# Scores of two half-groups of heads in one step, alternating between the lower and upper 64 partitions

## The chip, the cores and the metric

The kernel runs on one core of a Trainium2 chip. The metric is the device time of one execution in microseconds (us), as the median of several runs. TensorE (PE in the views, its weight loads PEld) multiplies matrices into eight PSUM banks; VectorE (DVE), ScalarE (ACT) and GpSimd (POOL) work element by element, and SyncE (SP) issues the transfers. Each engine takes its own instructions in program order, and the engines wait for each other by semaphores.

## The reference

The input x has 16 batch rows of 128 positions and 256 features. First comes a gated cross-attention of 16 heads of 16 features. Then come six layers, each an attention part and a feed-forward part, and at the end a gated sum. The attention part of a layer is what the change touches; cut to that, it reads:

```
qkv = shift_tokens(x) @ Wqkv                 # 256 -> 3 x 1024, 16 heads of 64
q, k = l2norm(q) * qs, l2norm(k) * ksc       # then rotated by position
sim = q @ k.T * 8, masked outside a band of 64 positions
out = softmax(sim) @ v                       # per head
x = out @ Wo + x
```

## The kernel before, in words

In a layer's attention part the work is cut into 32 units: one batch row (128 positions) and 8 of its 16 heads each. Per unit, the projections of q, k and v for units ahead are products with the layer's weights in two parts (steps Q, K and C, L320 to L322). VectorE multiplies q and k by the rotation tables and sums their squares (L1044 to L1053, method rotate), GpSimd adds the two halves of the rotation and scales by the inverse norm (L1232 to L1240). TensorE transposes four pairs of heads at a time (steps B0 for q and B1 for k, L642), and ScalarE copies the result to qkT (L850). In qkT the 64 features of one head of a pair lie in partitions 0 to 63, those of the other in partitions 64 to 127.

Scores are made in two steps per unit, S0 for the four heads in the lower 64 partitions and S1 for the four in the upper ones. Each step first writes the band mask into its own bank (bank 2 or 3) with one product of 512 columns (L611), and then adds four products over 64 partitions (L616). Each float32 product is two weight loads and two matmul instructions in the trace. Its last product tells VectorE (semaphore s_mm), which takes the maximum (L1075) and subtracts it (L1078). ScalarE takes the exponential (L829), TensorE transposes the probabilities (steps T0 and T1, L659), ScalarE copies them (L861), and TensorE multiplies them with the values (V0 and V1, L666). VectorE divides by the sums (L1093, L1096). In the next unit TensorE transposes the outputs (step O, L650), ScalarE writes their high part (L856) and VectorE the low part (L1088). Every fourth unit adds the product with the output weights (W0, W1), and in every odd unit VectorE prepares the input of a later batch row (step X, L1027 to L1031).

The order of the steps is written out by hand, one list per engine, and is followed in each unit:

```
PERIOD = ["N0", "S0", "O", "S1", "M0", "Q", "B0", "T0", "K", "B1", "V0", "T1", "W0", "R0", "C", "V1", "W1"]

DVE_PERIOD = ["N0", "S0", "O", "S1", "Q", "M0", "X", "V0", "K", "R0", "V1", "N2", "W1"]
ACT_PERIOD = ["O", "S0", "Q", "S1", "B0", "T0", "M0", "K", "T1", "B1", "C", "N1"]
```

Step O waits for the normalised outputs of the unit before (o_norm). Step V0 waits for the copied probabilities (t_copied). The product of step V1 waits until VectorE has read that of V0, which uses the same bank. Step B1 waits until ScalarE has copied what B0 wrote, which is in the same bank too. The transposes of the outputs and of the probabilities share bank 5.

Of the kernel before, what the change touches and what calls it, by code (L numbers as in the profile page):

```python
# [7 lines left out]
P = 128  # L8
# [8 lines left out]
BATCH, SEQ, DIM = 16, 128, 256  # L17
# [3 lines left out]
DEPTH, HEADS, DH = 6, 16, 64  # L21
# [10 lines left out]
GROUP = 4  # L32
# [19 lines left out]

PERIOD = ["N0", "S0", "O", "S1", "M0", "Q", "B0", "T0", "K", "B1", "V0", "T1", "W0", "R0", "C", "V1", "W1"]

DVE_PERIOD = ["N0", "S0", "O", "S1", "Q", "M0", "X", "V0", "K", "R0", "V1", "N2", "W1"]
ACT_PERIOD = ["O", "S0", "Q", "S1", "B0", "T0", "M0", "K", "T1", "B1", "C", "N1"]
# [8 lines left out]
def build(nc, x, ctx_1024, mask, g_xattn, g_ffn, Wq, bq, Wk, bk, Wv, bv, Wo, bo,  # L67
          Wqkv, q_scale, k_scale, Wout, ln_g, ln_b, W1, b1, W2, b2, rope, band, eye, out):
    with ExitStack() as stack:
        def sb(name, shape, dt=F32):  # L70
            return stack.enter_context(nc.sbuf_tensor(name, shape, dt))

        def sem(name):
            return stack.enter_context(nc.semaphore(name))

        bank = [stack.enter_context(nc.psum_tensor(f"bank{i}", [P, CH], F32)) for i in range(8)]
# [19 lines left out]
        ident_bf = sb("ident_bf", [P, P], BF16)  # L96
        band_f = sb("band_f", [P, P])
        band_bf = sb("band_bf", [P, P], BF16)
# [14 lines left out]
        def part(n):  # L113
            a = offset[0]
            offset[0] += n
            assert offset[0] <= work.shape[1], offset[0]
            return work[:, a:a + n]
# [10 lines left out]
        qkT = part(2 * CH).rearrange("p (s n) -> p s n", s=2)  # L128
# [77 lines left out]
        s_mm, s_max, s_sub, s_exp = sem("scores_done"), sem("max_ready"), sem("scores_minus_max"), sem("probs_ready")  # L206
# [19 lines left out]
        def primed(n):  # L226

            return n + 1
# [89 lines left out]
        def three(pe, out_ap, lhs, rhs, first, last):  # L318

            pe.matmul(out_ap, lhs(0), rhs(0), start=first, stop=False)  # L320
            pe.matmul(out_ap, lhs(0), rhs(1), start=False, stop=False)  # L321
            return pe.matmul(out_ap, lhs(1), rhs(0), start=False, stop=last)  # L322
# [44 lines left out]
        def BATCH_OF(unit, pair):  # L367


            if isinstance(pair, int):  # L370
                return unit // 2
            return pair * 2 + unit // 2 - 2

        def in_period(u, order=PERIOD):

            here = {"S": 0 <= u < UNITS, "T": 0 <= u < UNITS, "V": 0 <= u < UNITS, "Q": u + 2 < UNITS,
                    "K": u + 2 < UNITS, "B": 0 <= u + 1 < UNITS, "C": 0 <= u + 1 < UNITS, "O": u >= 1,
                    "W": u >= 4 and u % 4 == 0, "X": u % 2 == 1 and u + 3 < UNITS,
                    "M": u == UNITS - 1, "R": u == UNITS - 1, "N": u == UNITS}
            return [(step[0], int(step[1:] or 0)) for step in order if here[step[0]]]  # L380
# [115 lines left out]
        def _(pe):  # L496
# [93 lines left out]
            def chunk(bank_out, par, col):  # L590
                for k in range(KC):
                    ins = three(pe, bank_out, lambda s: xs[:, par, s, k, :], lambda s: wqkv[:, s, k, col:col + CH],
                                k == 0, k == KC - 1)
                return ins
# [8 lines left out]
            def period(u, g, layer, pair):  # L603

                odd = u % 2
                for kind, e in in_period(u):
                    if kind == "S":
                        pe.wait_ge(b_copied, primed(g * 2 + 2))
                        pe.wait_ge(s_sub, primed(g * 2))
                        b = bank[2 + e]  # L610
                        pe.matmul(b[:, :], ident_bf[:, :], band_bf[:, None, :].to_broadcast([P, GROUP, SEQ]),  # L611
                                  start=True, stop=True)
                        r = slice(DH * e, DH * e + DH)
                        for i in range(GROUP):
                            cols = slice(i * P, (i + 1) * P)
                            ins = pe.matmul(b[:, cols], qkT[r, 0, cols], qkT[r, 1, cols], start=False, stop=True,  # L616
                                            skip_group_check=True)
                        ins.then_inc(s_mm, 1)
                    elif kind in "QK":
                        n = "QK".index(kind)  # L620
                        if u == -2:
                            continue
                        nxt = g + 2 if u >= 0 else g + 1
                        if n == 0:
                            pe.wait_ge(xs_ready, primed(layer * BATCH + BATCH_OF(u + 2, pair) + 1))
                            pe.wait_ge(rotated, primed(nxt * 2))
                        else:
                            pe.wait_ge(v_copied, primed(nxt - 1))
                        chunk(bank[(3 * u + n) % 2][:, :], ((u + 2) // 2) % 2, n * INNER + odd * CH).then_inc(qk_mm, 1)
                    elif kind == "C":  # L630
                        nxt = g + 1 if u >= 0 else g

                        pe.wait_ge(rotated, primed(nxt * 2 + (3 if u + 2 < UNITS else 2)))
                        chunk(bank[3 * u % 2][:, :], ((u + 1) // 2) % 2, 2 * INNER + (1 - odd) * CH).then_inc(val_mm, 1)
                    elif kind == "B":
                        nxt = g + 1 if u >= 0 else g
                        pe.wait_ge(qk_ready, primed(nxt * 2 + e + 1))
                        pe.wait_ge(b_copied, primed(nxt * 2 + e))
                        if u == -1:
                            pe.wait_ge(f_added, primed(layer * 4))  # L640
                        for j in range(4):
                            ins = pe.transpose(bank[4][:, j * P:(j + 1) * P], qkr[:, e, j * P:(j + 1) * P], ident[:, :])  # L642
                        ins.then_inc(b_mm, 1)
                    elif kind == "O":

                        pe.wait_ge(o_norm, primed(g * 2))
                        pe.wait_ge(t_copied, primed(g * 2))
                        for i in range(4):
                            h = HPC * (1 - odd) + 2 * i
                            ins = pe.transpose(bank[5][:, i * P:(i + 1) * P], outs[:, h:h + 2, :], ident[:, :])  # L650
                        ins.then_inc(o_mm, 1)
                    elif kind == "T":
                        pe.wait_ge(s_exp, primed(g * 2 + e + 1))
                        if e == 0:
                            pe.wait_ge(o_lo, primed(g))
                        else:
                            pe.wait_ge(t_copied, primed(g * 2 + 1))
                        for i in range(GROUP):
                            ins = pe.transpose(bank[5][:, i * P:(i + 1) * P], probs[:, e, i * P:(i + 1) * P], ident[:, :])  # L659
                        ins.then_inc(t_mm, 1)  # L660
                    elif kind == "V":
                        pe.wait_ge(t_copied, primed(g * 2 + e + 1))
                        pe.wait_ge(v_copied, primed(g + 1))
                        pe.wait_ge(o_norm, primed(g * 2 + e))
                        for i in range(GROUP):
                            ins = pe.matmul(bank[6][:, i * VA:(i + 1) * VA], probsT[:, e, i * P:(i + 1) * P],  # L666
                                            vals[:, HPC * odd + 2 * i + e, :], start=True, stop=True)
                        ins.then_inc(v_mm, 1)
                    elif kind == "W":
                        gp = layer * (BATCH // 2) + (pair - 1 if u < UNITS else pair)  # L670
                        if e == 0:
                            pe.wait_ge(o_lo, primed(gp * 4 + 4))
                            pe.wait_ge(x_added, primed(gp))
                        for c in range(OC):
                            ins = three(pe, bank[7][:, e * 2 * SEQ:(e + 1) * 2 * SEQ], lambda s: wout[:, s, c, e * P:(e + 1) * P],
                                        lambda s: oT[:, s, c, :], c == 0, c == OC - 1)
                        ins.then_inc(w_mm, 1)

                    elif kind in "MRN":
                        ffn_norm[kind](e, layer * 4, 0)  # L680

            run_periods = periods(pe, period, lambda layer: arrive(pe))

            def m_step(k, gt, t):
# [76 lines left out]
            with pe.Fori(0, BATCH // 4) as two_:  # L761
                for par in range(2):
                    pe.wait_ge(fin_copied, primed(two_ * 2 + par + 1))
                    pe.wait_ge(fin_ok, primed(two_ * 2))
                    for b in range(2):
                        for c in range(KC):
                            ins = pe.transpose(bank[par][:, b * DIM + c * P:b * DIM + (c + 1) * P],
                                               x_cols[:, par, c, b * P:(b + 1) * P], ident[:, :])
# [527 lines left out]
```

## Time and profile before

| what | value |
|---|---|
| timed runs | 3628.51 us median of 3 (3625.45 to 3632.04) |
| span of the profiled execution, first to last instruction | 3621.4 us |
| TensorE, matmul | 3462.4 us busy, 96% of the span |
| TensorE, weight loads | 2926.8 us, 81% |
| VectorE | 2565.4 us, 71% |
| ScalarE | 1545.6 us, 43% |
| GpSimd | 1561.7 us, 43% |

The profiled execution has no time of its own beside its span; the timed runs lie 4 to 11 us above that span, which is what surrounds the first and the last instruction. Matmuls are pipelined and their ends are modelled, so a busy TensorE may still have room between its instructions.

### The profile page before, as it was taken

To read this page: it belongs to the slowest core of one execution; us is meant where nothing else is said; L and a number is where in the kernel's file an instruction comes from. 1 tells how busy PE (TensorE), PEld (TensorE's weight loads), DVE (VectorE), ACT (ScalarE), POOL (GpSimd) and SP (SyncE) were. 2 spreads that over 40 slices of the span, in tenths; PEclk is the share of its full clock that TensorE was granted. 3 is DMA by queue.
4 is the path that set the end of the run, shared out by engine and by line. 5 is a ranking of instruction groups with operands and counts; after the bars stand their busy time and mean duration, and the time that the engine had idled before them with its cause. 6 is when DMAs were issued, how large, how long until landed. Compare 5 with 4: busy or idle time off the path is not lost.

```text
span 3621.4 us, 64786 instructions
## 1 busy us (share of the span) xinstructions
PE 3462.4 (96%) x21404; PEld 2926.8 (81%) x21404; DVE 2565.4 (71%) x5217; ACT 1545.6 (43%) x2756; POOL 1561.7 (43%) x1213
## 2 busy tenths in 40 slices
PE   6999899999999999999999999999999999999998
PEld 5888688887788887788887888887888877888876
DVE  3554887765887756878756877856877856877755
ACT  3433444444444434444444444434444434444443
POOL 0000666630666630666620766611666612666610
PEclk8887899999999999999999999999999999999998
DMA  2000100001000001000001000000000001000001
GB/s 66 30 24 28 37 1 0 0 14 35 24 0 0 0 14 42 17 0 0 0 21 36 17 0 0 0 25 32 17 0 0 0 25 32 16 0 0 0 31 64
DMA packets 63187, 58.74 MB, mean 16 GB/s; under 512 B 29892, under 2 KB 54592, under 8 KB 63040
## 3 DMA queue, kind: packets, MB, share of 16 engines
q1 hardware_dynamic: 63040, 56.88, 5.3%
q8 instruction: 80, 1.31, 0.1%
q14 instruction: 67, 0.55, 0.0%
HBM read 52.67 MB, written 4.19 MB: 16 GB/s over the span
## 4 chain that ended last, share of the span: by engine, by line
PE 75%; DVE 17%; issue 5%; ACT 2%; POOL 1%; DVEq 0%; DMA 0%; POOLq 0%; SPq 0%; ACTq 0%
PE bank L320 14%; PE bank L322 13%; PE bank L321 13%; PE bank L616 9%; PE bank L666 5%; DVE work L1044 4%; PE bank L650 3%; DVE work L1046 3%; DVE work L1049 3%; PE bank L659 3%; PE bank L642 3%; DVE work L1053 2%; PE bank L517 2%; PE bank L611 2%; PE bank L559 2%
## 5 line engine op out<-in xcount | busy, mean ns | idle before, releaser
L1232 POOL TENSOR_TENSOR work<-work 128x512 f32<-128x512 f32 x384 | 487.8, 1270 | 987.6 <-DVE work L1046 985.2
L1236 POOL TENSOR_TENSOR work<-work,half 128x8 f32<-128x8 f32 x384 | 644.1, 1677 | 29.2
L320 PE MATMUL bank<-wqkv,xs 128*128 128x512 f32 x1156 | 507.3, 439 | 16.5 <-DVE work L1046 11.5
L322 PE MATMUL bank<-wqkv,xs 128*128 128x512 f32 x1156 | 458.7, 397 | 0.0
L616 PEld LDWEIGHTS bank<-work 64*128 64x128 f32 x3072 | 370.1, 187 | 109.4 <-issue 109.4
L321 PE MATMUL bank<-wqkv,xs 128*128 128x512 f32 x1156 | 456.3, 395 | 0.0
L616 PE MATMUL bank<-work 64*128 64x128 f32 x3072 | 443.7, 285 | 0.0
L1240 POOL TENSOR_TENSOR work<-work 128x512 f32<-128x512 f32 x384 | 400.6, 1043 | 30.1
L666 PEld LDWEIGHTS bank<-work 128*128 128x128 f32 x3072 | 394.1, 194 | 23.5 <-issue 7.4
L666 PE MATMUL bank<-work 128*128 128x65 f32 x3072 | 393.4, 272 | 5.2 <-ACT work L861 5.2
L1044 DVE TENSOR_TENSOR work<-bank,rope_q 128x256 f32<-128x256 f32 x772 | 289.5, 416 | 130.5 <-ACT work L837 110.4
L856 ACT CAST parts<-bank 128x512 fp32r<-128x512 f32 x192 | 112.4, 585 | 580.2 <-PE bank L650 580.2
L837 ACT ACTIVATE work<-bank 128x512 f32<-128x512 f32 x372 | 222.1, 597 | 285.8 <-PE bank L322 285.8
L320 PE MATMUL bank<-parts,w 128*128 128x512 f32 (+2 forms) x816 | 334.3, 410 | 0.0
L322 PE MATMUL bank<-parts,w 128*128 128x512 f32 (+2 forms) x816 | 318.6, 390 | 0.0
L321 PE MATMUL bank<-parts,w 128*128 128x512 f32 (+2 forms) x816 | 317.8, 389 | 0.0
L861 ACT COPY work<-bank 128x512 f32<-128x512 f32 x384 | 227.0, 591 | 206.7 <-PE bank L659 206.7
L1075 DVE TENSOR_REDUCE work<-bank 128x4 f32<-128x512 f32 x384 | 263.0, 685 | 48.8 <-PE bank L616 41.6
L829 ACT ACTIVATE work<-work 128x512 f32<-128x512 f32 x384 | 241.2, 628 | 101.2 <-DVE work L1078 99.0
L1255 POOL TENSOR_TENSOR work<-work,half 128x4 f32<-128x4 f32 x24 | 24.2, 1007 | 594.9 <-DVE work L1126 594.9
L1078 DVE TENSOR_TENSOR work<-bank,work 128x512 f32<-128x512 f32 x384 | 265.5, 691 | 21.2
L320 PEld LDWEIGHTS bank<-wqkv,xs 128*128 128x128 f32 x1156 | 220.3, 191 | 67.1 <-DVE work L1046 14.1
(135 smaller groups left out, 6974.5 us busy)
## 6 DMA issues: line engine op xcount, KB each, us to landing
work<-in_L_ffn_Wqkv_dram SPq DMA_DIRECT2D x42, 512.0 KB, 3.6
work<-in_L_ffn_W_dram SPq DMA_DIRECT2D x24, 341.0 KB, 3.2
work<-in_L_ffn_Wo_dram SPq DMA_DIRECT2D x14, 512.0 KB, 3.4
work<-in_x_dram SPq DMA_DIRECT2D x32, 128.0 KB, 2.1
work<-in_L_ffn_W_dram SPq DMA_DIRECT2D x6, 512.0 KB
work<-in_ctx_dram SPq DMA_DIRECT2D x16, 128.0 KB, 2.1
x_after_xattn<-work SPq DMA_DIRECT2D x16, 128.0 KB, 1.9
work<-x_after_xattn SPq DMA_DIRECT2D x8, 256.0 KB, 2.8
```

The costliest lines, as they stand in the source:

```text
L320: pe.matmul(out_ap, lhs(0), rhs(0), start=first, stop=False)
L321: pe.matmul(out_ap, lhs(0), rhs(1), start=False, stop=False)
L322: return pe.matmul(out_ap, lhs(1), rhs(0), start=False, stop=last)
L616: ins = pe.matmul(b[:, cols], qkT[r, 0, cols], qkT[r, 1, cols], start=False, stop=True, skip_group_check=True)
L666: ins = pe.matmul(bank[6][:, i * VA:(i + 1) * VA], probsT[:, e, i * P:(i + 1) * P], vals[:, HPC * odd + 2 * i + e, :], start=True, stop=True)
L829: nc.scalar.activation(probs[:, e, :], probs[:, e, :], ACT.Exp, scale=8.0).then_inc(s_exp, 1)
L1044: nc.vector.tensor_tensor(d2[:, :, a:a + HALF], src[:, :, b:b + HALF], sin[:, None, a:a + HALF].to_broadcast([P, HPC, HALF]), ALU.mult)
L1075: nc.vector.tensor_reduce(smax[:, e, :], s3, AX_X, ALU.max).then_inc(s_max, 1)
L1078: nc.vector.tensor_tensor(probs[:, e, :].rearrange("p (h t) -> p h t", h=GROUP), s3, smax[:, e, :, None].to_broadcast([P, GROUP, SEQ]), AL ...
L1232: nc.gpsimd.tensor_tensor(qkr[:, n, :], m1[:, n, :], m2[:, n, :], ALU.add).then_inc(rope_sum, 1)
L1236: nc.gpsimd.tensor_tensor(rnorm[:, n, :], norm2[:, n, :], half[:, 0:HPC], ALU.pow).then_inc(rnorms, 1)
L1240: nc.gpsimd.tensor_tensor(q3, q3, rnorm[:, n, :, None].to_broadcast([P, HPC, DH]), ALU.mult).then_inc(qk_ready, 1)
```

## The change

Steps S0 and S1 become one. It first writes the band mask into both banks, and then issues the products of the two halves by turns: head pair by head pair, the one in the lower 64 partitions into bank 2 and the one in the upper 64 into bank 3. The last product of each half tells VectorE as before. In TensorE's list S1 falls out, so step O comes behind all scores of its unit. The lists of VectorE and ScalarE are unchanged.

```diff
-PERIOD = ["N0", "S0", "O", "S1", "M0", "Q", "B0", ...
+PERIOD = ["N0", "S0", "O", "M0", "Q", "B0", ...
...
-                        b = bank[2 + e]
-                        pe.matmul(b[:, :], ident_bf[:, :], band_bf[:, None, :].to_broadcast([P, GROUP, SEQ]),
-                                  start=True, stop=True)
-                        r = slice(DH * e, DH * e + DH)
+                        for half_ in range(2):
+                            pe.matmul(bank[2 + half_][:, :], ident_bf[:, :], band_bf[:, None, :].to_broadcast([P, GROUP, SEQ]),
+                                      start=True, stop=True)
                         for i in range(GROUP):
                             cols = slice(i * P, (i + 1) * P)
-                            ins = pe.matmul(b[:, cols], qkT[r, 0, cols], qkT[r, 1, cols], start=False, stop=True,
-                                            skip_group_check=True)
-                        ins.then_inc(s_mm, 1)
+                            for half_ in range(2):
+                                r = slice(DH * half_, DH * half_ + DH)
+                                ins = pe.matmul(bank[2 + half_][:, cols], qkT[r, 0, cols], qkT[r, 1, cols], start=False, stop=True,
+                                                skip_group_check=True)
+                                if i == GROUP - 1:
+                                    ins.then_inc(s_mm, 1)
```

## Rows read from the trace of the kernel before

**Rows 1.** The page: span, and busy us (share) of engines; groups: busy us, mean ns, idle before.
```profile
span 3621.4 us, 64786 instructions
...
PE 3462.4 (96%) x21404; PEld 2926.8 (81%) x21404; DVE 2565.4 (71%) x5217; ACT 1545.6 (43%) x2756; POOL 1561.7 (43%) x1213
...
L616 PEld LDWEIGHTS bank<-work 64*128 64x128 f32 x3072 | 370.1, 187 | 109.4 <-issue 109.4
...
L666 PE MATMUL bank<-work 128*128 128x65 f32 x3072 | 393.4, 272 | 5.2 <-ACT work L861 5.2
```

**Rows 2.** Timeline, TensorE, one plain unit: start us, length us, what.
```profile
1011.70 0.38 PE L611 MATMUL bank<-band_bf,ident_bf 128*128 128x512 bf16 x1
...
1012.00 0.96 PEld L616 LDWEIGHTS bank<-work 64*128 64x128 f32 x8 [0.26 <-issue]
1012.00 1.16 PE L616 MATMUL bank<-work 64*128 64x128 f32 x8
...
1013.09 0.65 PE L650 MATMUL bank<-ident,work 128*128 128x128 f32 x4
...
1013.58 0.38 PE L611 MATMUL bank<-band_bf,ident_bf 128*128 128x512 bf16 x1
...
1014.98 0.50 PE L320 MATMUL bank<-wqkv,xs 128*128 128x512 f32 x1
...
1016.47 0.60 PE L642 MATMUL bank<-ident,work 128*128 128x128 f32 x4
...
1019.16 1.00 PE L666 MATMUL bank<-work 128*128 128x65 f32 x8
...
1022.68 0.38 PE L611 MATMUL bank<-band_bf,ident_bf 128*128 128x512 bf16 x1
```

**Rows 3.** Waits: who waited for whom, us in total, times, longest.
```profile
PE bank L650 <- DVE work L1096: 52.1, 84, 0.6
```

**Rows 4.** Timeline, VectorE, end of an X unit and start of the next.
```profile
998.63 0.74 DVE L1044 TENSOR_TENSOR work<-bank,rope_q 128x256 f32<-128x256 f32 x2
...
1001.63 0.42 DVE L1096 TENSOR_TENSOR work<-bank,work 128x256 f32<-128x256 f32 x1
1001.97 0.68 DVE L1075 TENSOR_REDUCE work<-bank 128x4 f32<-128x512 f32 x1
```

**Rows 5.** Timeline, TensorE, start of that next unit.
```profile
1000.02 0.38 PE L611 MATMUL bank<-band_bf,ident_bf 128*128 128x512 bf16 x1
...
1002.11 0.66 PE L650 MATMUL bank<-ident,work 128*128 128x128 f32 x4 [0.62 <-DVE work L1096]
```

**Rows 6.** Timeline, VectorE and ScalarE, the plain unit of rows 2.
```profile
1013.20 0.69 DVE L1075 TENSOR_REDUCE work<-bank 128x4 f32<-128x512 f32 x1 [0.66 <-PE bank L616]
...
1013.78 0.58 ACT L856 CAST parts<-bank 128x512 fp32r<-128x512 f32 x1 [2.06 <-PE bank L650]
...
1013.92 0.69 DVE L1078 TENSOR_TENSOR work<-bank,work 128x512 f32<-128x512 f32 x1
1014.53 0.68 DVE L1088 TENSOR_TENSOR parts<-bank,parts 128x512 fp32r<-128x512 f32 x1
...
1015.13 0.68 DVE L1075 TENSOR_REDUCE work<-bank 128x4 f32<-128x512 f32 x1
...
1015.84 0.69 DVE L1078 TENSOR_TENSOR work<-bank,work 128x512 f32<-128x512 f32 x1
...
1017.16 0.62 ACT L829 ACTIVATE work<-work 128x512 f32<-128x512 f32 x1
...
1017.29 0.75 DVE L1044 TENSOR_TENSOR work<-bank,rope_q 128x256 f32<-128x256 f32 x2 [0.76 <-ACT work L837]
...
1017.68 0.58 ACT L850 COPY work<-bank 128x512 f32<-128x512 f32 x1
...
1018.14 0.60 ACT L861 COPY work<-bank 128x512 f32<-128x512 f32 x1
...
1021.28 0.75 DVE L1044 TENSOR_TENSOR work<-bank,rope_q 128x256 f32<-128x256 f32 x2
```

More of the change, by code:

```diff
@@ L47 @@
 VECTORS = 7
-PERIOD = ["N0", "S0", "O", "S1", "M0", "Q", "B0", "T0", "K", "B1", "V0", "T1", "W0", "R0", "C", "V1", "W1"]
+PERIOD = ["N0", "S0", "O", "M0", "Q", "B0", "T0", "K", "B1", "V0", "T1", "W0", "R0", "C", "V1", "W1"]
 DVE_PERIOD = ["N0", "S0", "O", "S1", "Q", "M0", "X", "V0", "K", "R0", "V1", "N2", "W1"]
```

## The prediction

> **What bounds the kernel now.** I read the page first: TensorE is busy 96% of the span, VectorE 71% [rows 1], so TensorE looks like the bound. Then one unit of the attention loop, engine by engine. A unit (8 heads of one batch row) runs from one band product (L611) to the next but one, and the plain unit takes 1022.68 - 1011.70 = 10.98 us on TensorE, without a visible gap [rows 2]. The list of waits shows where that is not so: the transposes of the outputs (step O, L650) waited 84 times for VectorE's normalisation (L1096), 52.1 us in all, 0.62 us each [rows 3]. These are the units that follow one in which VectorE also prepares the next batch row (step X, 14 in each of 6 layers): there VectorE ends the normalisation at 1001.63 + 0.42 = 1002.05 and step O begins at 1002.11 [rows 4, 5]. Such a unit takes 1011.70 - 1000.02 = 11.68 us [rows 2, 5]. So TensorE sets the pace in plain units, and VectorE in every second one.
>
> In the plain unit I then read what the score step costs. From its band product to the next step is 1013.09 - 1011.70 = 1.39 us: 0.30 us until the first score product, then eight products (four heads, each float32 product being two instructions: 3072 weight loads in 384 steps of eight [rows 1]) and a way out [rows 2]. The eight weight loads take 0.96 us, one alone 187 ns [rows 1, 2], so they begin (0.96 - 0.187) / 7 = 0.11 us apart. The products with probabilities (L666) stream 65 columns in place of 128, and their eight, 272 ns each, too begin about (1.00 - 0.27) / 7 = 0.10 us apart [rows 1, 2], so it is the weight load, not the stream, that keeps the pace.
>
> **The change, part by part.** The same instructions are issued: two band products, sixteen score products. Three things differ.
>
> First, one entry and one exit go. Per unit there were two passages of 1.39 and 1.40 us (1014.98 - 1013.58) with step O between. In one passage, with the pace unchanged, step O begins at 1.39 + 0.23 (the second band product; six products of 512 columns take 1014.98 to 1016.47, 0.25 us each with their entry) + 8 x 0.11 = 2.50 us after the first band product, where the two together cost 2.79. That is 0.29 us of TensorE per unit.
>
> Second, the pace may change. Neighbouring pairs of instructions now use the lower and the upper 64 partitions of the array. No line of this trace has two such neighbours, so the price is unknown and I bound it. If nothing runs at once the pace stays at 0.11 us. If the two halves load and stream independently, each half keeps its 0.11 us and an instruction comes each 0.055: TensorE would save a further 8 x 0.11 = 0.9 us per unit. The bound on the bad side is in the second rival.
> The Trainium skill, "TensorEngine Tiling (Array Packing)", section Key Properties, says that different tiles can load weights and multiply in parallel; by that the sum is the 3480 us below. "TensorE: Matmul & The Clock Gate", section LDWEIGHTS, says that a weight load costs its columns whatever its rows, and by that, if loads pass singly, the sum is the 3566 us below. The same page says that a load overlaps running products only when the row group differs; here the trace disagrees, since loads begin 0.11 us apart while products of the same half stream.
>
> Third, the order changes, and this decides what is kept. VectorE's work on the first four heads starts when their last product is done. Now that is 1013.20 - 1011.70 = 1.50 us after the band product [rows 2, 6]. The last product of the first half becomes the fourteenth of sixteen: behind the first (long) interval come twelve of 0.055 or of 0.11 where six of 0.11 came, and one band product more. So VectorE starts at r = 1.50 + 0.23 + 12 x 0.055 - 6 x 0.11 = 1.73 us in the one case and 1.50 + 0.23 + 0.66 = 2.39 in the other, later than now in both. From there a chain leads back to TensorE [rows 6]: maximum 0.72, subtraction 0.61, the low part of the outputs (L1088) 0.60, maximum 0.71, subtraction 0.69, together 3.33; then ScalarE in its fixed order: exponential 0.52 to the next start, the copy of q and k (L850) 0.46, the copy of the first probabilities (L861) 0.60, and 0.06 for two hand-overs (one from VectorE to TensorE takes 0.06 in [rows 4, 5]; I take half of it for each): 1.64. The product with those probabilities (L666) can't start before r + 4.97.
> Now it starts at 1019.16 - 1011.70 = 7.46, and the copy ended at 1018.74: 0.42 us of slack. Behind it come 1022.68 - 1019.16 = 3.52 us to the next unit.
>
> *Plain unit.* Halves at once: 1.73 + 4.97 = 6.70, unit 10.22 (gain 0.76). TensorE alone would arrive sooner: step O at 1.39 + 0.23 + 2 x 0.055 = 1.73, and 1019.16 - 1013.09 - 1.40 = 4.67 us later at 6.40, so about 0.3 us of a new wait stands before L642 or L666, for ScalarE. Pace unchanged: step O at 2.50 makes its cast end at 2.50 + 0.69 + 0.58 = 3.77, 0.08 us after VectorE wants it, so 2.39 + 0.08 + 4.97 = 7.44, unit 10.96 (gain 0.02): the 0.29 us saved is lost again in that wait.
>
> *Unit after X.* The 0.62 us before step O is covered by scores, since they now all stand ahead of it. Halves at once: VectorE ends the second subtraction of the unit before at 1.73 + 3.33 = 5.06, is at the rotation of k 1021.28 - 1017.29 = 3.99 later [rows 6], and ends the normalisation 1002.05 - 998.63 = 3.42 after that [rows 4], at 12.47, or 2.25 into this unit. It starts the maximum at 2.17 (in the trace's unit too it began 0.08 before that end, at 1001.97 [rows 4]). Step O starts at 2.31, its cast costs 0.11 more, so L666 comes at 2.17 + 4.97 + 0.11 = 7.25 and the unit is 10.77 (gain 0.91). Pace unchanged: 5.80 + 3.99 + 3.42 - 10.96 = 2.25, before the scores are ready, so the unit is 10.96 (gain 0.72).
>
> Other edits cost nothing that I can find: no DMA is moved; the wait for the last unit's subtraction is long over, and at a layer's end the mean of the next stage waits behind all scores as before. GpSimd's 8 us per unit (1561.7 us busy [rows 1], nearly all of it in 192 units) fits into 10.2.
>
> **The sum.** Pairs of units: 84. Halves at once: 84 x (0.76 + 0.91) = 140 us. Of the other 24 units, at the layers' ends, which lack steps, I give half of 0.76: 9 us. Together 149. The profiled span is 3621.4 us and the median of the timed runs 3628.5; the 7 us lie outside the span and stay. 3628.5 - 149 = **3480 us**. With the pace unchanged: 84 x (0.02 + 0.72) = 62, so 3566 us.
>
> **The rivals.**
> *Pace unchanged* (chance 0.29): 3566 us. For it: the load keeps the pace everywhere, and a load is never seen to begin before the product ahead of it. Against it: nowhere could it have been seen, as neighbours here share all rows.
> *Changing halves costs time* (0.12), slower. Entering the 64-row products already costs: the eight products' starts span 1.16 - 0.27 = 0.89 us (the last taken as long as L666's), of which six intervals of 0.11 are 0.66, so the first is 0.23, about 0.11 too long [rows 2]. If each change of half costs this, six changes lie ahead of the first half's last product: r = 2.39 + 0.66, every unit 10.96 + 0.66 = 11.62, and the time is 84 x 0.58 + 24 x 0.64 = 64 us worse, 3692 us. It turns slower above 0.74 / 2 / 6 = 0.06 us for each change. Against it: the rows hold such a cost only where the full-array product gives way to the 64-row ones.
> *Nothing is gained* (0.07): pace unchanged, and the wait that step O loses comes back whole before L642 or L666, because VectorE and ScalarE are later than my chain has them by 0.37 us per unit. 3628 us, within 0.2%, which is about what a measurement of this kernel can tell from no change.
>
> **How the numbers follow.** Halves at once has 0.52 and its own range of 3455 to 3510 (a pace of 0.075 adds 0.24 to r, some 20 us where VectorE doesn't hide it; a shorter chain gives 25). The range 3455 to 3600 takes in the unchanged pace too and leaves out the slower case, half of the no-gain case and the edges, about 2 in 10. Faster by over 0.2%: 0.81. Within 0.2%: 0.07. Slower: 0.12.
>
> **What would show it.** The score products of one unit start 0.055 us apart, sixteen in about 1.1 us (right), or take 2 us (unchanged) or more (slower). The wait of L650 for L1096 stays at some 0.6 us in every second unit if halves run at once (all else in that unit is earlier), and goes to nearly nothing otherwise. A wait of L642 for L850, or of L666 for L861, of about 0.3 us per unit appears. VectorE's wait for L616 falls in plain units. The forecast is wrong if the pace stays, or if TensorE waits at a place the chain above doesn't have, for instance at step C for the rotation of q.

## The result, and the profile after

The changed kernel takes 3524.0 us (median of 4 runs, 3523.8 to 3528.1) against 3627.8 us before: a ratio of 0.9717, 95% interval 0.9703 to 0.9731, 104 us less. The forecast was 3480 us, 149 us less, with a range of 3455 to 3600.

The page of the changed kernel; its line numbers are one higher than before in the score step (L616 is L617) and two higher behind it (L650 is L652, L666 is L668).

```profile
span 3526.3 us, 64594 instructions
...
PE 3296.8 (93%) x21404; PEld 2745.0 (78%) x21404; DVE 2547.0 (72%) x5217; ACT 1533.3 (43%) x2756; POOL 1564.1 (44%) x1213
...
PE 55%; DVE 29%; issue 10%; ACT 3%; DVEq 1%; DMA 0%; ACTq 0%; SPq 0%; POOLq 0%; POOL 0%
```

The same 21404 products are there [rows 1], but TensorE is busy 93% of a shorter span. The third line is the chain that ended last: VectorE's share of it is 29%, where it was 17% before. The timeline of one odd unit, TensorE, VectorE and ScalarE, answers to [rows 2, 6]:

```profile
998.44 0.59 PE L611 MATMUL bank<-band_bf,ident_bf 128*128 128x512 bf16 x2
...
998.96 0.97 PEld L617 LDWEIGHTS bank<-work 64*128 64x128 f32 x16 [0.42 <-issue]
998.96 1.16 PE L617 MATMUL bank<-work 64*128 64x128 f32 x16
...
1000.05 0.66 PE L652 MATMUL bank<-ident,work 128*128 128x128 f32 x4
1000.16 0.69 DVE L1077 TENSOR_REDUCE work<-bank 128x4 f32<-128x512 f32 x1 [0.88 <-PE bank L617]
...
1001.49 0.68 DVE L1090 TENSOR_TENSOR parts<-bank,parts 128x512 fp32r<-128x512 f32 x1
...
1002.80 0.69 DVE L1080 TENSOR_TENSOR work<-bank,work 128x512 f32<-128x512 f32 x1
...
1003.53 0.63 ACT L831 ACTIVATE work<-work 128x512 f32<-128x512 f32 x1 [0.79 <-DVE work L1080]
1004.07 0.57 ACT L852 COPY work<-bank 128x512 f32<-128x512 f32 x1
...
1004.53 0.59 ACT L863 COPY work<-bank 128x512 f32<-128x512 f32 x1
...
1004.78 0.63 PE L644 MATMUL bank<-ident,work 128*128 128x128 f32 x4 [0.42 <-ACT work L852]
...
1005.24 1.04 PE L668 MATMUL bank<-work 128*128 128x65 f32 x8
...
1008.78 0.59 PE L611 MATMUL bank<-band_bf,ident_bf 128*128 128x512 bf16 x2
```

Sixteen score products now stand in the 1.16 us that eight took [rows 2]. A stretch of 10 ns at 999.00 shows how: two products and two loads of L617 in flight that began together.

```profile
998.96 0.19 PEld L617 LDWEIGHTS bank<-work 64*128 64x128 f32 x2 [0.42 <-issue]
998.96 0.38 PE L617 MATMUL bank<-work 64*128 64x128 f32 x2
```

Sixteen loads in 0.97 us, the last of 0.19, are eight pairs 0.11 us apart: each half keeps its own pace and both halves load and stream at once. That is the likeliest case of the forecast. The Trainium skill, "TensorEngine Tiling (Array Packing)", section Key Properties, says that different tiles can load weights and multiply in parallel; the trace agrees.

The list of waits, against [rows 3]: who waited for whom, us, times, longest.

```profile
PE bank L644 <- ACT work L852: 80.5, 180, 1.8
...
PE bank L652 <- DVE work L1098: 33.5, 84, 0.4
```

The wait before step O fell from 0.62 to 0.40 us in each of the 84 units after X, and a new wait of 0.40 us (mean) stands in 174 units before the transposes of k: TensorE has outrun ScalarE's copy of q. The other six of the 180 waits, 1.83 us each, stand in unit 30 of a layer, and stood there before the change too.

Unit by unit, from the first band product of a unit to that of the next, in us, mean over the six layers (all six agree to 0.06 but for unit 30, and the last of the seven units with W in a layer, unit 28, is left out):

| unit | before | after |
|---|---|---|
| odd, before a unit with W / other | 10.98 / 10.99 | 10.35 / 10.45 |
| after X, without W | 11.67 | 10.71 |
| with W | 17.47 | 16.72 |
| first of a layer: 1, 2, 3, 4 | 10.98, 11.68, 10.98, 17.47 | 10.77, 11.42, 10.77, 17.31 |
| last but one: 30 | 11.73 | 13.42 |

Four units in the middle of a layer gain 51.11 - 48.23 = 2.88 us. There are six such groups in each of six layers: 104 us (105 with unit 28, which falls from 17.47 to 16.51). The eight units at a layer's ends give nothing: in the six layers together they take 4 us more than before. Units 1 to 4 gain 0.84 us per layer and units 0 and 29 another 0.7, but unit 30 loses 1.7, and the last unit, up to the first product of the feed-forward part, 0.5 (23.40 for 22.92). The spans of these two profiled executions differ by 95 us and not by 104. The missing 6 us lie outside the attention parts, most of them ahead of the first unit (397.0 us against 393.3), a time that varies from 392.8 to 397.8 us among the runs whose work ahead of it is the same; and the profiled execution of the changed kernel was the slowest of its four.

### The profile page after: what moved, and what is told of

The parts are those of the page before. It is cut to its first block, busy times and chain, and to the rows that moved or that the text cites. A ratio compares the mean times of both kernels' runs of the same rounds, so it can differ in the third digit from the quotient of the medians.

```text
span 3526.3 us, 64594 instructions
## 1 busy us (share of the span) xinstructions
PE 3296.8 (93%) x21404; PEld 2745.0 (78%) x21404; DVE 2547.0 (72%) x5217; ACT 1533.3 (43%) x2756; POOL 1564.1 (44%) x1213
## 4 chain that ended last, share of the span: by engine, by line
PE 55%; DVE 29%; issue 10%; ACT 3%; DVEq 1%; DMA 0%; ACTq 0%; SPq 0%; POOLq 0%; POOL 0%
PE bank L320 10%; PE bank L322 10%; PE bank L321 10%; DVE work L1077 6%; PE bank L668 5%; DVE work L1046 4%; DVE work L1080 4%; DVE work L1048 3%; DVE work L1051 3%; PE bank L617 3%; DVE work L1055 2%; PE bank L517 2%; DVE parts L1090 2%; PE bank L644 2%; PE bank L559 2%
## 5 line engine op out<-in xcount | busy, mean ns | idle before, releaser
L668 PEld LDWEIGHTS bank<-work 128*128 128x128 f32 x3072 | 398.1, 196 | 24.9 <-issue 6.7
L668 PE MATMUL bank<-work 128*128 128x65 f32 x3072 | 402.8, 275 | 5.3 <-ACT work L863 5.3
L644 PEld LDWEIGHTS bank<-ident,work 128*128 128x128 f32 x1536 | 178.8, 142 | 183.7 <-issue 153.4
L644 PE MATMUL bank<-ident,work 128*128 128x128 f32 x1536 | 240.1, 280 | 81.6 <-ACT work L852 80.5
L1048 DVE TENSOR_TENSOR work<-bank,rope_q 128x512 f32<-128x512 f32 x386 | 262.6, 680 | 0.0
```

Source lines behind the costliest of these rows:

```text
L1048: nc.vector.tensor_tensor(d1, src, cos[:, None, :].to_broadcast([P, HPC, DH]), ALU.mult).then_inc(rotated, 1)
```

## The experiments

Times are medians beside the kernel before on the same chip (3625.7 to 3627.7 us); ratios are to that, with their 95% interval.

**Order alone.** TensorE's list of the kernel before reads S0, S1, O.

```diff
-PERIOD = ["N0", "S0", "O", "S1", "M0", ...
+PERIOD = ["N0", "S0", "S1", "O", "M0", ...
```

> The kernel before with only TensorE's list changed: S0, S1, O in place of S0, O, S1; two separate score passages, each with its own band product, nothing alternates. My chain: r stays 1.50 us, step O starts 2.79 us after the first band product, its cast ends at 4.06, 1.2 us after VectorE wants it, so the odd unit becomes about 11.25 us (now 10.98) and the unit after X about 11.25 too (now 11.68): 84 x (0.43 - 0.27) = 13 us gained, 3615 us. Rival 1, the order is worth what the wait before step O cost: 52 us gained, 3576 us. Rival 2, the order is worth nothing or less: 3628 us or above.

Measured: 3670.7 us, 1.0118 (1.0102 to 1.0133), 43 us slower. Rival 2 held, and by more than it said; my small gain was wrong. Its timeline shows a unit after X, band product at 1015.01:

```profile
1017.82 0.66 PE L650 MATMUL bank<-ident,work 128*128 128x128 f32 x4
...
1018.51 0.59 ACT L856 CAST parts<-bank 128x512 fp32r<-128x512 f32 x1 [3.48 <-PE bank L650]
...
1019.13 0.69 DVE L1088 TENSOR_TENSOR parts<-bank,parts 128x512 fp32r<-128x512 f32 x1 [0.76 <-ACT parts L856]
1019.74 0.68 DVE L1075 TENSOR_REDUCE work<-bank 128x4 f32<-128x512 f32 x1
```

The wait before step O is gone, but VectorE idles 0.76 us for the cast of a late step O, and its second maximum, whose scores had long been there, waits behind that. Units are 11.43 us (11.52 in half of the odd ones, 17.23 with W). My chain had 11.25; the low part began 0.06 us later than it said, and the chain from there to L666 took 0.12 us longer, mostly in the hand-overs from VectorE to ScalarE and from ScalarE to TensorE. Unit 30 takes 14.15.

**Order on both engines.** The same, and VectorE's list too reads S0, S1, O.

```diff
-DVE_PERIOD = ["N0", "S0", "O", "S1", "Q", ...
+DVE_PERIOD = ["N0", "S0", "S1", "O", "Q", ...
```

> The kernel before with S0, S1, O on TensorE and on VectorE both (two passages, no alternation). With TensorE's list alone it was 43 us slower. My theory for that loss: VectorE kept the low part of the outputs (L1088) between its two score steps, and step O, now late, held the second score step up by over a us. With VectorE's list changed too, the second maximum starts right behind the first subtraction, TensorE sets the pace again, units are about 11.0 us and the covered wait shows: 50 us faster than before, 3565 to 3590 us. Rival: step O being late holds up something else (the transposes T0, which need the same bank): still 3628 us or above.

Measured: 3606.6 us, 0.9945 (0.9931 to 0.9959): 62 us better than with TensorE's list alone, each beside its own kernel before, so VectorE's fixed order made that loss. But the gain over before is 19 us and not 50; the time lies between my range and the rival's. The odd unit is 10.90, near the expected 11.0. The unit after X is 11.23 and the one with W 17.38, and the list of waits shows the rival's mechanism at work:

```profile
PE bank L659 <- DVE parts L1088: 28.1, 66, 0.5
```

The transposes of the probabilities need bank 5, which L1088, now the last of the three, still reads. The 66 waits are those of the units with W (0.5 us) and of units at a layer's ends. In the units after X without W the same hold shows as a later start: L659 comes 0.73 us behind L642, where it comes 0.43 behind in the odd unit, and 0.14 us after L1088 has ended.

**One passage, no alternation.** The changed kernel with the loops over halves and heads exchanged.

```diff
-                        for i in range(GROUP):
-                            for half_ in range(2):
+                        for half_ in range(2):
+                            for i in range(GROUP):
```

> The changed kernel with both band products first, then the eight score products of the lower half and then the eight of the upper half: one passage, no alternation. My theory, that alternation halves the time of the sixteen products and that this shows as an earlier step O: score products 0.11 us apart, r = 1.73 us, step O at 2.50, VectorE waits for its cast, units of about 10.96, some 50 us slower than the changed kernel, 3566 to 3585 us. Rival, the chain through VectorE and ScalarE sets the unit whatever the pace of the scores: as the changed kernel, 3524 us.

Measured: 3564.8 us, 0.9829 (0.9816 to 0.9842): 41 us slower than the changed kernel, so the pace counts. The odd units are 10.79 and 10.89, 0.44 longer than with alternation; the units after X are 10.79 (0.08 longer) and those with W 16.73 (the same). There VectorE is late from the unit before and doesn't see when the scores come. In the odd unit VectorE starts as early as with alternation (1.71 us after the band product); it is step O that comes later, and VectorE then waits 0.34 us for its cast (L857). But this run is no clean measure of the pace:

```profile
952.14 0.59 PE L611 MATMUL bank<-band_bf,ident_bf 128*128 128x512 bf16 x2
952.66 1.71 PE L617 MATMUL bank<-work 64*128 64x128 f32 x16
954.30 0.66 PE L651 MATMUL bank<-ident,work 128*128 128x128 f32 x4
```

One after another, sixteen products would take 0.23 + 14 x 0.11 + 0.27 = 2.04 us. They took 1.71, and step O came at 954.30 - 952.14 = 2.16 us, not at 2.50: part of the second half ran beside the first though the program has them in turn. The single records show it: 0.55 us after the first product, with three of the first half still to start, one of the second half starts within 0.01 us of the fifth, and two more pairs follow. (The records don't name the half; I take it from the two rows of starts, each 0.11 us apart.) So 41 us is less than the whole worth of two halves at once; a run in which nothing overlaps was not made.

**Copies first.** The changed kernel; ScalarE copies the results of B0 and T0 ahead of the second exponential.

```diff
-ACT_PERIOD = ["O", "S0", "Q", "S1", "B0", "T0", "M0", ...
+ACT_PERIOD = ["O", "S0", "Q", "B0", "T0", "S1", "M0", ...
```

> The changed kernel with ScalarE's list changed: the copies of steps B0 and T0 come ahead of the exponential of S1 (O, S0, Q, B0, T0, S1). My theory, that TensorE's new wait before L644 and L668 comes from ScalarE taking these copies behind the second exponential: that wait goes from 80 us to under 10, the odd unit falls from 10.4 to about 10.0 and the others by about 0.2 until VectorE's own work (20.2 us per pair of units) bounds them: 3465 to 3490 us. Rival, VectorE is the bound already: the wait moves to another place and the time stays at 3524 us.

Measured: 3448.9 us, 0.9514 (0.9501 to 0.9527): 75 us better than the changed kernel, more than expected. L644 no longer waits for L852 at all: the list of groups has 6.5 us of idle time before it, from other causes.

```profile
L644 PE MATMUL bank<-ident,work 128*128 128x128 f32 x1536 | 232.2, 274 | 6.5 <-DVE X L1157 4.0 <-POOL work L1242 2.5
```

Units are 10.10 and 10.20 (odd), 10.42 (after X) and 16.31 (with W), and unit 30 falls to 9.5 us, which alone is 23 us over six layers and was not in my expectation: its wait of 1.83 us for L852 goes too, and its granted clock stays at 1.00. TensorE now waits for VectorE, before step O:

```profile
PE bank L652 <- DVE work L1098: 54.8, 84, 0.7
```

**Copies first, kernel before.** The same line in the kernel before.

> The kernel before with ScalarE's list alone changed as in the run that took the copies of B0 and T0 ahead of the second exponential. My theory: before the change TensorE had 0.42 us of slack there and waited for VectorE's normalisation in every second unit, which this list doesn't touch, so nothing moves: 3620 to 3635 us. Rival: the 75 us that the list gave to the changed kernel belong to the list, whatever the scores do: about 3550 us.

Measured: 3611.3 us, 0.9959 (0.9945 to 0.9972), 14 us better, which is below the expected range. Every unit of the regular part is as before (10.98, 11.68, 17.47); only unit 30 moves, from 11.73 to 8.89 us, 17 us over six layers. So in the regular units the list is worth nothing until the scores are faster: ScalarE's order was not a bound before the change and became one by it.

**Copies first, no alternation.** Both edits in one.

> One passage without alternation (lower half, then upper half) and the new list of ScalarE. With the old list alternation was worth 41 us (3565 against 3524). My theory: there the chain through VectorE and ScalarE hid part of the faster scores, in the units after X and with W; with the copies first that chain is off the path, TensorE's 0.6 us per unit show nearly in full where VectorE leaves room, and alternation is worth 60 to 100 us: 3510 to 3550 us. Rival: VectorE bounds most units now, so alternation is worth 40 us or less: 3490 us or below.

Measured: 3488.2 us, 0.9618 (0.9605 to 0.9631). With the copies first alternation is worth 39 us (41 if each is taken beside its own kernel before), with the old list 41. My theory (60 to 100) fell and the rival held: the odd units gain 0.43, those after X and with W nothing (10.42 and 16.31 in both). VectorE is busy 10.18 of the 10.42 us after X. In the units with W TensorE is busy half a us longer without alternation (16.22 us against 15.67) and the unit is no longer, so TensorE doesn't set those either; that VectorE does, being late from the unit before, is argued from the order and not shown by a run.

**A fuller unit 30.** The changed kernel with thirteen band products into bank 7, which nobody reads there.

```diff
                     elif kind == "B":
+                        if u == UNITS - 2:
+                            if e == 0:
+                                pe.wait_ge(x_added, primed(layer * (BATCH // 2) + pair))
+                            for _ in range(5 if e == 0 else 8):
+                                pe.matmul(bank[7][:, :], ident_bf[:, :], ...)
```

> The changed kernel with thirteen band products more in the unit before the last of each layer, into a bank that nobody reads then (five ahead of step B0, eight ahead of B1); the output is not touched. There TensorE is half idle and its granted clock falls to 0.54 for the rest of the unit, which lasts 13.4 us where it lasted 12.0 before the change. If the idle time brings the lower clock and that makes the unit longer: granted clock near 1.0 in that unit, 11.5 to 12 us, about 10 us less over six layers, 3514 us. Rival, VectorE and ScalarE set that unit: 3524 us or, with the added products on the path, up to 10 us more.

Measured: 3507.3 us, 0.9668 (0.9654 to 0.9681): 17 us better than the changed kernel, by more work. Busy time by stretch in unit 30 of the fourth layer (us, then PE, PEld, DVE, ACT and POOL busy with their instructions, then granted clock), first of the kernel before, then of the changed one, then of this one:

```profile
2378.14:2384.50 6.36, 4.53 (x33) 3.46 (x33) 4.81 (x10) 2.92 (x7) 4.25 (x4) 1.00 0.00 0
2384.50:2390.12 5.62, 5.62 (x30) 4.92 (x30) 0.60 (x2) 1.85 (x5) 0.00 (x0) 0.70 0.00 0
```

```profile
2315.06:2321.10 6.04, 3.34 (x32) 2.34 (x31) 4.90 (x10) 2.49 (x6) 4.25 (x4) 1.00 0.00 0
2321.10:2328.42 7.32, 7.03 (x31) 6.47 (x32) 0.61 (x2) 2.53 (x6) 0.00 (x0) 0.54 0.00 0
```

```profile
2304.17:2310.21 6.04, 5.95 (x45) 3.61 (x44) 4.89 (x10) 2.49 (x6) 4.24 (x4) 1.00 0.00 0
2310.21:2314.67 4.46, 4.36 (x32) 3.77 (x32) 0.61 (x2) 2.28 (x6) 0.00 (x0) 1.00 0.00 0
```

This unit has no projections of q and k. With faster scores TensorE is busy 3.34 of 6.04 us in its first part where it was 4.53 of 6.36, and then the granted clock falls to 0.54 of full speed, mostly the lower of its two levels, 1.2 GHz. The rest takes 7.32 us. Filled up, it stays at 1.00 and the same rest takes 4.46. The kernel before lost the clock there too (0.70), and it has a case without the loss: in its first layer the clock stays at 1.00, and unit 30 takes 10.39 us, where it takes 11.98 to 12.01 in the other five.

**Less weight work on VectorE.** The changed kernel, but the low parts of the feed-forward weights in the attention loop from 8 columns each (and w1 and w2 cleared at the start, which puts off the first unit by some 7 us).

```diff
-                    ins = nc.vector.tensor_tensor(dst(1), raw[0:rows, i % 2, a:b], dst(0).bitcast(F32), ALU.subtract)
+                    n = 8 if kind else b - a
+                    ins = nc.vector.tensor_tensor(dst(1)[:, 0:n], raw[0:rows, i % 2, a:a + n], dst(0)[:, 0:n]...
```

> The changed kernel, but in each layer's attention VectorE makes the low part of each feed-forward weight row from 8 columns only (the rest stays zero), so its output is not the reference's. In the changed kernel VectorE is 97% busy in units 1 to 3 of a layer, where this work falls (10.8, 11.4, 10.8 us, against 10.35 to 10.7 later). My theory: it is VectorE's weight work that holds these units: they fall to 10.4, 10.7 and 10.4, W's unit behind them from 17.3 to 16.7, some 2 us per layer, 12 us in all: 3512 us. Rival: ScalarE's copies of the same rows (or the longer start of a layer) hold them: 3524 us.

Measured: 3511.2 us, 0.9683 (0.9667 to 0.9699). Units 1 to 4 are 10.35, 10.72, 10.35 and 16.68, as in the middle of a layer: 2.2 us per layer, 13 us in all. Unit 30 falls too, by 1.2 us, which with 0.3 of unit 29 is about what the clearing costs.

**Less weight work on ScalarE.** The same cut in ScalarE's copies instead.

> The changed kernel, but ScalarE copies only 8 columns of each feed-forward weight row there (VectorE's work is whole; the output is not the reference's). My theory, VectorE's weight work holds units 1 to 3: no change in them, 3520 to 3526 us. Rival, ScalarE's copies hold them: 3512 us.

Measured: 3532.4 us, 0.9743 (0.9727 to 0.9759). Units 1 to 4 are 10.77, 11.41, 10.75 and 17.30, unchanged; 7 of the 8 us lie ahead of the first unit (404.2 us against 397.0). So it is VectorE's share of the weights that held these units. The windows of the changed kernel over units 1 and 2 say it too (VectorE, the third figure with a count, is busy 10.52 of 10.80 and 10.97 of 11.40 us):

```profile
1446.20:1457.00 10.80, 10.15 (x74) 8.22 (x72) 10.52 (x24) 6.24 (x13) 8.46 (x7) 1.00 0.11 35
1457.00:1468.40 11.40, 10.18 (x74) 8.22 (x72) 10.97 (x24) 6.19 (x13) 7.91 (x7) 1.00 0.11 31
```

**The clamp in another form.** Copies first, and VectorE's clamp of the squared norms as a maximum of two tensors.

```diff
-                nc.vector.tensor_scalar(norm2[:, n, :], norm2[:, n, :], 1e-24, None, ALU.max)...
+                nc.vector.tensor_tensor(norm2[:, n, :], norm2[:, n, :], tiny[:, :], ALU.max)...
```

> The changed kernel with the copies first, and the clamp of the squared norms on VectorE (128x8) written as a maximum with a constant tile in place of a maximum with a number. The clamp takes 0.17 us where GpSimd is idle beside it and 0.75 to 0.91 where GpSimd's addition runs, and ends when that ends; VectorE bounds the units now. My theory: the form with two tensors doesn't wait for GpSimd, gives VectorE 0.5 us or more per unit, and the time falls from 3449 to about 3390 to 3420 us. Rival: any small operation of VectorE waits there: 3449 us.

Measured: 3449.2 us, 0.9513 (0.9500 to 0.9526), no difference. The first row is of copies first, the second of this run:

```profile
L1055 DVE TENSOR_SCALAR work<-work 128x8 f32<-128x8 f32 x386 | 268.6, 696 | 13.3
```

```profile
L1057 DVE TENSOR_TENSOR work<-work,tiny 128x8 f32<-128x8 f32 x386 | 265.4, 688 | 13.3
```

The clamp takes the same 0.69 us on average in either form. In both runs each of the 371 clamps that take over 0.3 us ends 0.02 to 0.03 us behind the end of a GpSimd operation on a 128x512 tile that runs beside it. Why it does so stays open.

## Why the prediction was right, and where it was too large

*The pace.* Right: halves at once, 0.11 us per pair, 0.055 per instruction. The two of a pair start together and not 0.055 us apart as I had them, so step O came at 1.61 us and not at 1.73.

*The chain.* Right, to 0.1 or 0.2 us. VectorE starts at 1000.16 - 998.44 = 1.72 us (forecast 1.73), L668 at 1005.24 - 998.44 = 6.80 (6.70), the odd unit is 10.34 (10.22; the other half of the odd units, 10.45). The unit after X is 10.71 (10.77), but there two misses nearly cancel, which is luck: VectorE began 0.22 us earlier in it than forecast (1.95 for 2.17), since the odd unit ahead of it was that much longer, and the chain from there to L668 took 0.14 us longer. For the same reason the wait before step O is 0.40 us, where I expected it to stay near 0.6:

```profile
987.72 0.59 PE L611 MATMUL bank<-band_bf,ident_bf 128*128 128x512 bf16 x2
...
989.67 0.68 DVE L1077 TENSOR_REDUCE work<-bank 128x4 f32<-128x512 f32 x1
989.81 0.66 PE L652 MATMUL bank<-ident,work 128*128 128x128 f32 x4 [0.40 <-DVE work L1098]
```

The new wait stands before L644 for L852, where it was put, 0.42 us in the odd unit shown and not 0.3. One sign was wrong: VectorE's wait for the scores in plain units did not fall but rose, from 0.66 to 0.88 us; my own chain had its start later than before. That the chain, and not TensorE, sets the unit was shown by the copies-first run: taking ScalarE's two copies out of it gave 0.25 to 0.4 us per regular unit, while the same edit gave them nothing in the kernel before.

*The sum.* 149 us were forecast and 104 measured. The time lies in the range as a whole, but not in the 3455 to 3510 that I gave for halves at once, the case that came true. Two terms were too large. In the 24 middle units of a layer two pairs were to gain 2 x 1.67 = 3.34 us and gained 2.88, 36 times: 16 us. It lies in the odd units (0.13 to 0.22 each) and in those with W, which I had as units after X without looking: 0.75 in place of 0.91. The step that failed is the other one, the eight units at a layer's ends: 2 x 6 more pairs at 1.67 us, 20 us, and 9 us for the rest, 29 us in all. They gave nothing, and in the profiled executions they took 4 us more. I had looked at the middle of a layer alone. In units 1 to 4 VectorE also makes weights, so it was the bound and a faster TensorE shows little; taking that work away gave 2.2 us per layer and brought them to the times of the middle. In unit 30 TensorE is busy less with the scores shorter; the granted clock of its second part fell from 0.70 to 0.54, and 1.7 us per layer were lost; filling the gap gave them back and more. I had given this unit half of a plain unit's gain; that a faster TensorE could cost time there was not in the forecast. The 7 us between the span and the median of the timed runs were misread too, without effect on the sum: the execution profiled after the change took 3528.1 us with a span of 3526.3, so 1.8 us lie outside the span, and the rest is the difference between executions.

*The rivals.* Unchanged pace was priced at 3566 us, and the run without alternation took 3564.8, but with step O at 2.16 and not 2.50, so the agreement is partly luck. That changing halves costs time is refuted by the pairs. That the wait comes back whole fell too, though about 0.4 us per unit did come back as the wait for L852. Of the 104 us, the order alone is a loss of 43, one passage (in which some products already run in pairs) turns that into a gain of 63, and alternation adds 41; the steps don't add up one by one, since each is only worth what VectorE's and ScalarE's order lets through.

The best version run is the changed kernel with the copies first, 3448.9 us.

## What to carry to other kernels

Products over the lower and the upper 64 partitions, here into different banks (one bank for both was not tried), run in pairs, so issue them next to each other; then follow their first result through the other engines' fixed lists to where TensorE needs it back, since that chain says how much is kept. When TensorE gets faster, rewrite the other engines' orders with it: one line of ScalarE's list was worth 75 us after the change and 14 before. Count the ends of a loop apart: where work is missing or added, another engine may be the bound, and an idle TensorE may lose its clock.

## What the runs showed of the hardware that I had not expected

With the halves in turn in the program, sixteen products still took 1.71 us in place of 2.04: TensorE started products of the second half beside the fifth, seventh and eighth of the first, ahead of the program's order. So what stands ahead of the forecast, that each engine takes its instructions in program order, does not hold for TensorE to the letter. And adding 13 products to a unit made it 2.9 us shorter (13.42 to 10.50), by keeping the granted clock at 1.00 where it had been 0.54.
